# Narrow attentions: queries and keys projected once and laid out by transfers through memory off the chip, VectorE's products kept in the slot that follows

## The edit

Queries and keys are projected once, with plain weights, in two tiles of 128 rows (`t0`, `t1`). ScalarE keeps the high parts, VectorE subtracts the low ones, into `parts`; SyncE writes them to an image in memory off the chip in three transfers (768 KB in all), in the order of 32 rows a head, and reads the image (with constant rows that were written once) back into `heads` (1 MB). The maxima are turned into four rows for each half of a batch (`nm0`, `nm1`), split by ScalarE and VectorE, and put into their rows by two small transfers. GpSimd's work on queries, keys and maxima goes. The repeated scores follow after seven slots in place of three, the products of a batch are made one batch earlier, and the output one later, so that a stage runs from batch -2 to batch 9 in place of -1 to 8. VectorE keeps most products in the slot after the one in which PE makes them; ScalarE keeps both tiles of the values; statistics of finished rows and the next normalisation have slots of their own.

```diff
-NARROW_JOBS = {0: (("nm3", -1), ("oT1", -1), ("t1", 0)), 1: (("v0", 0),), 2: (("nm0", 0), ("oT2", -1), ("t2", 0)), 3: (("v1", 0),),
-               4: (("nm1", 0), ("oT3", -1), ("t3", 0)), 5: (("xT", 1), ("mixT", -1)), 6: (("nm2", 0), ("oT0", 0), ("t0", 1)),
-               7: (("o", -1),)}
+NARROW_JOBS = {0: (("nm1", -1), ("oT3", -2), ("t0", 1)), 1: (("mixT", -2),), 2: (("oT0", -1), ("t1", 1)), 3: (),
+               4: (("nm0", 0), ("oT1", -1), ("o", -2)), 5: (("xT", 2),), 6: (("oT2", -1), ("v0", 1)), 7: (("v1", 1),)}
...
+AT_ONCE = ("oT3", "nm0", "nm1")
...
-LAG = 3
+LAG = 7
...
-NARROW_NUMBER = {job: n for n, job in enumerate(job for b in range(-1, B + 1) for slot in range(PAIRS) for job in narrow_jobs(b, slot))}
+def vector_jobs(b, slot):
+
+    before = (b, slot - 1) if slot else (b - 1, PAIRS - 1)
+    late = [job for job in narrow_jobs(*before) if job[0] not in AT_ONCE] if before[0] >= -2 else []
+    now = [job for job in narrow_jobs(b, slot) if job[0] in AT_ONCE]
+    return [job for job in now if job[0] == "oT3"] + late + [job for job in now if job[0] != "oT3"]
+
+
+NARROW_NUMBER = {job: n for n, job in enumerate(job for b in range(-2, B + 2) for slot in range(PAIRS) for job in narrow_jobs(b, slot))}
...
-    g = b * PAIRS + slot - 5
-    return g // 2 if slot % 2 and 0 <= g < B * PAIRS else None
+    g = b * PAIRS + slot - LAG - 2
+    return g // 2 if g % 2 == 0 and 0 <= g < B * PAIRS else None
...
+    images = [nc.dram_tensor(f"images{t}", (2, P, 4, S), F32).ap() for t in range(2)]
...
+        a.parts = [sb(f"parts{n}_{u}", [P, 4, S], F32R, where) for u in range(2)]
+        a.heads = [[sb(f"heads{n}_{u}{t}", [P, 2, 4, S], F32R, where) for t in range(2)] for u in range(2)]
+        a.v = [sb(f"v{n}_{u}", [P, TT, H, PAD], F32, where) for u in range(3)]
         a.wv_parts, a.wo_parts = ([sb(f"nw{m}_{part}{n}", [P, DC, D], F32R, where) for part in ("hi", "lo")] for m in "vo")
-        a.peaks = sb(f"peaks{n}", [P, 2, 4, TT], F32, where)
-        a.peaks_apart = [sb(f"peaks_apart{n}_{u}", [P, TT, P], F32, where) for u in range(2)]
+        a.peaks = sb(f"peaks{n}", [P, 2, TT, H // 2], F32, where)
...
@@ -668,14 +686,13 @@
 
                 new, old = pair_at(b, slot), pair_at(b, slot, LAG)
                 if new is not None:
-                    if new % 2 == 0:
-                        wait_kept(f"t{slot // 2}", b)
-                        pe.wait_ge(s.k_ones, new // 2 + 1)
+                    if new % 4 == 0:
+                        pe.wait_ge(s.spread[new // 4 % 2], 16 * (b + 1))
                     if new:
                         pe.wait_ge(s.rowmax, new)
                 if old is not None:
-                    if old % 2 == 0:
-                        wait_kept(f"nm{old % PAIRS // 2}", old // PAIRS)
+                    if old % 4 == 0:
+                        pe.wait_ge(s.shifted[old // 4 % 2], 32 * (old // PAIRS + 1))
...
@@ -684,15 +701,15 @@
                     for i in range(2):
                         to = slice(i * 2 * S + tile_ * S, i * 2 * S + (tile_ + 1) * S)
                         if new is not None:
-                            t, r = slot // 2, slice((slot % 2 * 2 + i) * PAD, (slot % 2 * 2 + i + 1) * PAD)
-                            scored = pe.matmul(duo[0][:, to], (a.q, a.q_shift)[part][r, t, at], (a.hi[:, :, 1], a.k_ones)[part][r, t, :],
-                                               start=part == 0, stop=part == 1)
+                            u, t, r = b % 2, slot // 2, slice((slot % 2 * 2 + i) * PAD, (slot % 2 * 2 + i + 1) * PAD)
+                            scored = pe.matmul(duo[0][:, to], a.heads[u][t // 2][r, t % 2, 2 * part, at],
+                                               a.heads[u][t // 2][r, t % 2, 2 * part + 1, :], start=part == 0, stop=part == 1)
                     for i in range(2):
                         to = slice(i * 2 * S + tile_ * S, i * 2 * S + (tile_ + 1) * S)
                         if old is not None:
-                            t, r = old % PAIRS // 2, slice((old % 2 * 2 + i) * PAD, (old % 2 * 2 + i + 1) * PAD)
-                            turned = pe.matmul(duo[1][:, to], (a.hi[:, :, 1], a.k_ones)[part][r, t, at], (a.q, a.q_shift)[part][r, t, :],
-                                               start=part == 0, stop=part == 1)
...
@@ -725,18 +742,20 @@
                 elif name[0] == "t":
                     wait_kept("xT", b)
                     cols = slice(int(name[1]) * P, (int(name[1]) + 1) * P)
-                    product(to[:, 0:S], of_chunk((w.q_hi, w.q_lo), cols), of_chunk(a.xn_parts, slice(0, S)))
+                    product(to[:, S:2 * S], of_chunk((w.q_hi, w.q_lo), cols), of_chunk(a.xn_parts[b % 2], slice(0, S)))
                     if cross:
                         pe.wait_ge(s.src, b + 1)
-                    last = product(to[:, S:2 * S], of_chunk((w.k_hi, w.k_lo), cols), of_chunk(src, slice(0, S)))
+                    last = product(to[:, 0:S], of_chunk((w.k_hi, w.k_lo), cols), of_chunk(src, slice(0, S)))
                 elif name[0] == "v":
                     tokens = slice(int(name[1]) * P, (int(name[1]) + 1) * P)
...
-                    for qt in range(TT):
-                        last = pe.transpose(to[:, qt * P:(qt + 1) * P], a.peaks_apart[n % 2][:, qt, :], ident[:])
+                    n = b * 2 + int(name[2])
+                    pe.wait_ge(s.rowmax, 4 * n + 4)
+                    for half in range(2):
+                        for qt in range(TT):
+                            last = pe.transpose(to[0:H // 4, half * S + qt * P:half * S + (qt + 1) * P],
+                                                a.peaks[:, n % 2, qt, half * 4:half * 4 + 4], ident[:])
                 elif name[:2] == "oT":
...
                 made(last, name, b)
 
             pe.wait_ge(s.w_lo, 1)
-            for b in range(-1, B + 1):
+            for b in range(-2, B + 2):
                 for slot in range(PAIRS):
                     burst(b, slot)
+                    for name, of in narrow_jobs(b, slot):
+                        if name[:2] == "nm":
+                            job(name, of)
                     n = four_at(b, slot)
                     if n is not None:
                         weigh(n)
                     for name, of in narrow_jobs(b, slot):
-                        job(name, of)
+                        if name[:2] != "nm":
+                            job(name, of)
...
+                    t = int(name[1])
                     act.wait_ge(s.made[k], n + 1)
-                    act.activation(a.hi[:, int(name[1])].rearrange("p a n -> p (a n)"), frm[:], ACT.Copy).then_inc(s.hi, 1)
-                elif name == "v0":
+                    if b:
+                        act.wait_ge(s.written[t], 16 * 3 * b)
+                    act.activation(a.parts[t][:, 1:3].rearrange("p a n -> p (a n)"), frm[:], ACT.Copy).then_inc(s.hi, 1)
+                elif name[0] == "v":
                     act.wait_ge(s.made[k], n + 1)
-                    act.activation(a.v[b % 2][:, 0, :, 0:HD1], frm[:, 0:D].rearrange("p (h d) -> p h d", d=HD1),
+                    act.activation(a.v[b % 3][:, int(name[1]), :, 0:HD1], frm[:, 0:D].rearrange("p (h d) -> p h d", d=HD1),
                                    ACT.Copy).then_inc(s.kept[k], 1)
+                elif name[:2] == "nm":
+                    t = int(name[2])
+                    act.wait_ge(s.made[k], n + 1)
+                    if b:
+                        act.wait_ge(s.shifted[t], 32 * b)
+                    act.activation(a.peak_rows[t][0][:], frm[0:H // 4, :], ACT.Copy).then_inc(s.peak_hi, 1)
                 elif name == "xT":
                     act.wait_ge(s.made[k], n + 1)
-                    act.activation(a.xn_parts[0][:].rearrange("p c n -> p (c n)"), frm[:], ACT.Copy).then_inc(s.xn_hi, 1)
+                    act.activation(a.xn_parts[b % 2][0][:].rearrange("p c n -> p (c n)"), frm[:], ACT.Copy).then_inc(s.xn_hi, 1)
                 elif name == "mixT":
                     act.wait_ge(s.made[k], n + 1)
...
@@ -1374,27 +1413,24 @@
             def maxima(g):
 
                 dve.wait_ge(s.scores, g + 1)
-                if g % 2 == 0 and g >= 4:
-                    dve.wait_ge(s.peaks, g // 2 - 1)
-                dve.tensor_reduce(a.peaks[:, g // 2 % 2, g % 2 * 2:g % 2 * 2 + 2, :].rearrange("p i q -> p (i q)"),
-                                  duo[0][:].rearrange("p (q k) -> p q k", k=S), AX, ALU.max, negate=True).then_inc(s.rowmax, 1)
+                if g % 4 == 0 and g >= 8:
+                    k, n = nth_job(f"nm{g // 4 % 2}", g // 8 - 1)
+                    dve.wait_ge(s.made[k], n + 1)
+                dve.tensor_reduce(a.peaks[:, g // 4 % 2, :, g % 4 * 2:g % 4 * 2 + 2].rearrange("p q i -> p i q"),
+                                  duo[0][:].rearrange("p (i q k) -> p i q k", i=2, k=S), AX, ALU.max, negate=True).then_inc(s.rowmax, 1)
 
             def keep(name, b):
                 k, n = nth_job(name, b)
```

(189 more changed lines are left out.)

45 lines of the change are left out of this document (21 added, 24 removed).

## The program it belongs to

```python
def _L0_xattn_ref(xq, xk, xv, Wq, Wk, Wv, Wo, bo):   # xq normalised x, xk = xv = ctx
    q, k, v = proj(xq, Wq), proj(xk, Wk), proj(xv, Wv)          # (8, 256, 16 heads, 16)
    dot = scaling * jnp.einsum('bmhf,bnhf->bhmn', q, k)
    attn = jax.nn.softmax(dot, axis=-1)
    out = jnp.einsum('bhmn,bnhf->bmhf', attn, v)
    return jnp.einsum('bmhf,ehf->bme', out, Wo_hf) + bo
x = x + _L0_xattn_ref(_layernorm(x), ctx_1024, ctx_1024, ...)
x = x + _L1_attn_ref(_layernorm(x), ...)      # the same on q, k, v of x, no bias
```

## Where the time went without the edit

| | |
|---|---|
| time, median of 3 runs | 1293.64 us (1288.68 to 1293.76) |
| the profiled execution: its time, its span | 1291.5 us, 1289.4 us |
| busy, whole span: PE, DVE, ACT, POOL | 1062.1, 902.5, 686.1, 204.2 us |
| 560 to 620 us (second stage), busy: PE, DVE, ACT, POOL | 56.11, 47.77, 33.34, 25.33 us of 60 |
| 950 to 1000 us (fourth stage), busy: PE, DVE, ACT, POOL | 46.82, 39.81, 27.99, 15.56 us of 50 |
| row maxima start, second stage: first, last | 441.2, 628.7 us |
| row maxima start, fourth stage: first, last | 868.1, 1054.4 us |
| last addition to x in the fourth stage starts | 1070.5 us |
| granted PE clock: 430 to 441 us; 441 to 500; 500 to 640 | 0.61; 0.91; 1.00 |

### Profiler output for the unedited kernel

The page is one execution under the profiler, slowest core; times in us unless marked ns, Lnnn a source line. Parts: engine busy times, 40 slices in busy tenths (PEclk is TensorE's granted clock), DMA queues, the critical chain, the costliest instruction groups (busy, mean ns, idle before and its releaser), DMA issues.

```text
span 1289.4 us, 25716 instructions
## 1 busy us (share of the span) xinstructions
PE 1062.1 (82%) x8996; PEld 832.5 (65%) x8996; DVE 902.5 (70%) x2203; ACT 686.1 (53%) x1475; POOL 204.2 (16%) x353
## 2 busy tenths in 40 slices
PE   1899999999997589999869930958999986875997
PEld 1788888888885467777544410846777765654886
DVE  4687778778765478788554689347887876886665
ACT  2586576576565255555553767214555554342443
POOL 1000000000000154444200220003333323220000
PEclk9899999999999699999979975979999997996999
DMA  8000000000003000000000000010000001000000
GB/s 326 1 2 1 0 0 0 0 0 0 0 1 116 0 2 2 2 2 2 2 1 0 0 1 0 0 66 1 2 2 2 2 2 66 1 0 1 17 17 33
DMA packets 6224, 21.57 MB, mean 17 GB/s; under 512 B 1408, under 2 KB 3712, under 8 KB 5120
## 3 DMA queue, kind: packets, MB, share of 16 engines
q1 hardware_dynamic: 6144, 20.48, 4.2%
HBM read 18.38 MB, written 2.10 MB: 16 GB/s over the span
## 4 chain that ended last, share of the span: by engine, by line
PE 54%; DVE 23%; issue 12%; ACT 6%; DVEq 3%; DMA 1%; POOL 0%; SPq 0%; ACTq 0%; POOLq 0%
PE bank L499 22%; PE duo L499 7%; PE duo L688 4%; PE duo L578 4%; DVE peaks L1379 3%; PE duo L815 3%; DVE rowmax L1296 3%; PE bank L624 2%; PE bank L712 2%; ACT hi L1023 2%; PE bank L508 2%; DVE gate L1513 1%; PE bank L603 1%; DVE q L1388 1%; DVE p L1309 1%
## 5 line engine op out<-in xcount | busy, mean ns | idle before, releaser
L1379 DVE TENSOR_REDUCE peaks<-duo 128x4 f32<-128x1024 f32 x128 | 155.9, 1218 | 35.1 <-PE duo L688 35.0
L1016 ACT ACTIVATE pT<-duo 128x1024 f32<-128x1024 f32 x128 | 131.3, 1025 | 86.6 <-PE duo L694 81.1
L993 ACT ACTIVATE p<-duo,rowmax 128x128 f32<-128x128 f32 (+1 forms) x256 | 106.2, 425 | 112.7 <-DVE rowmax L1296 111.8
L1296 DVE TENSOR_REDUCE rowmax<-duo 128x1 f32<-128x128 f32 (+1 forms) x256 | 78.9, 351 | 44.2 <-PE duo L578 43.8
L688 PE MATMUL duo<-hi,q 32*128 32x256 f32 x512 | 81.3, 332 | 26.6 <-DVE peaks L1379 17.4
L1773 POOL TENSOR_SCALAR q_shift<-hi,top_rows 128x256 fp32r<-128x256 f32 x64 | 58.8, 919 | 261.9 <-ACT hi L1023 261.9
L508 PE MATMUL bank<-ident,wide_xn 128*128 128x128 f32 x160 | 31.0, 334 | 74.5 <-DVE wk_lo L1249 27.2
L815 PE MATMUL duo<-downT_w,up 128*128 128x256 f32 x192 | 43.1, 388 | 52.6 <-DVE up L1542 52.6
L688 PEld LDWEIGHTS duo<-hi,q 32*128 32x128 f32 x512 | 51.9, 187 | 47.6 <-issue 22.7
L1023 ACT ACTIVATE hi<-bank 128x512 fp32r<-128x512 f32 x64 | 38.3, 599 | 82.5 <-PE bank L499 82.5
L694 PE MATMUL duo<-q,hi 32*128 32x256 f32 x512 | 79.8, 329 | 1.6 <-DVE q_shift L1397 1.4
(11 more groups left out here) (287 smaller groups left out, 3185.8 us busy)
## 6 DMA issues: line engine op xcount, KB each, us to landing
x<-in_x SPq DMA_DIRECT2D x1, 2048.0 KB, 8.1
ctxT<-in_ctxT SPq DMA_DIRECT2D x1, 2048.0 KB, 8.5
expertT_w<-in_expertT SPq DMA_DIRECT2D x1, 2048.0 KB, 7.8
c_tok<-in_c_tok SPq DMA_DIRECT2D x1, 2048.0 KB, 8.3
out<-y SPq DMA_DIRECT2D x4, 512.0 KB, 2.9
wq<-in_wq SPq DMA_DIRECT2D x1, 1024.0 KB, 10.1
wk<-in_wk SPq DMA_DIRECT2D x1, 1024.0 KB, 12.1
wv<-in_wv SPq DMA_DIRECT2D x1, 1024.0 KB, 14.4
```

Of the source, the lines that this page charges most:

```text
L993: last = act.activation(a.p[:, h % a.p_ring, col:col + nk], bank[SCORES_IN[h]][:, col:col + nk], ACT.Exp, bias=rowmax[:, h, qt:qt + 1], ac ...
L1016: act.activation(a.pT[:, g % 4, :], duo[1][:], ACT.Exp).then_inc(s.exp, 1)
L1296: last = dve.tensor_reduce(rowmax[:, h, qt:qt + 1], bank[SCORES_IN[h]][:, col:col + nk], AX, ALU.max, negate=True)
L1379: dve.tensor_reduce(a.peaks[:, g // 2 % 2, g % 2 * 2:g % 2 * 2 + 2, :].rearrange("p i q -> p (i q)"), duo[0][:].rearrange("p (q k) -> p q ...
```

## A guess before measuring

PE was taken to hold the pace, VectorE close behind. Batches at 20.9 us save 23 us a stage; less 5 us at the start and 5 to 6 at the end, net 13 a stage, 26 for both: 1267 us (1240 to 1296).

## Measured

The edit cost 7.9% of the run time.

The kernel with the change takes 1393.22 us (median of 4 runs, 1389.32 to 1395.85) against 1291.85 us before (4 runs): a ratio of 1.0785, 95% interval 1.0748 to 1.0822. It is slower by 101 us.

The account below looks back on a forecast made before the run.

Parts of the forecast that it names:

- have two slots to land: In each batch, the small transfers that carry the row maxima were given two slots to land.
- the way to the slow side: Maxima transfers queue behind the images, each batch waits 3 us or more, about 1300 us; slower had chance 0.14.
- 14 us of transfers in a batch of 20.9 us: Transfers in one queue move 3.5 MB a batch, taking about 14 us of 20.9.
- a write of an image: At a stage's first burst, writing an image was estimated at 4 us from 512 KB and 2 MB rows.
- The read: At a stage's first burst, reading an image back was estimated at 5 us.
- The start: First burst waits for an image's write and read, partly replacing GpSimd's preparation and weight splits: 5 us later.
- The end: Four more slots of lag, each about 1.5 us, give back 5 to 6 us at a stage's end.
- the work that the change takes off PE and VectorE: Per batch, PE loses two projection products, 2.84 us; VectorE loses 1.8 us and one copy of values.
- 20.9 us a batch in place of 23.9: A batch of eight slots in the two narrow attentions was to fall from 23.9 us to 20.9 us.
- PE's 19.5: After the change PE was to need about 19.5 us a batch.
- nearly level at 18.5 us: VectorE was to need about 18.5 us a batch, maxima of 1.22 us a slot included, nearly level with PE.

## Review

### Why the prediction was wrong

The prediction was 1267 us, 26 us faster; it measured 1393.22 us, 101 us slower.

- **The main cause.** Once a batch PE waited 7 to 8 us (10.2 us in the first) for two transfers of 8 KB that carry the row maxima: 53.8 us of waits in the second stage and 54.5 us in the fourth, against a loss of 101 us. They stood last in SyncE's program: it first waited for the write of an image to land, then issued the read of that image and three more writes. So maxima that were ready at 528.8 us were issued at 532.7 and landed at 539.6. With the order of SyncE's program alone altered, so that the first half's maxima are issued ahead of the images, and with all bytes on the same queue, the kernel took 1296.16 us in one run, and the waits for maxima in the second stage fell to 3.8 us: about 97 of the 101 us are due to that order.
- **The step that failed** was that the small transfers "have two slots to land", and would mostly do so. The prediction named their queueing behind the images as the way to the slow side, but priced it at 3 us or more a batch and 1300 us in all. It added up bytes (14 us of transfers in a batch of 20.9 us) and found room; what counts is the time from "ready" to "landed" through one in-order issuer. That was 10.8 us in the batch looked at: 3.8 us until SyncE came to the maxima, and 6.9 us from the first issue to the last landing, behind the images on the same queue. With no image on its way the same pair took 2.4 us. Nor did the prediction have the price of the clock: after such a wait the granted clock was 0.53 for 4.5 us, which I estimate at 2 us more a batch.
- **A size that was off**: a write of an image was estimated at 4 us, from loads. From the data being ready to the last write's landing it took 8.3 us (521.64 to 529.94): issues of 0.6 us each, and 6.97 us after the last of them. The read, estimated at 5 us, took 5.4. Two writes of 7 us and two reads of 5.4 make 24.8 us when laid end to end, longer than the batch of 20.9 us into which 14 us of transfers were to fit.
- **The start** was to be 5 us later; the first maxima came 11.5 us later after the stage's root, since the write (8.2 us from 440.38) and the read (5.5 us) stand in a row there, 13.7 us in place of the 9 expected, and replace only 1.5 us of GpSimd's work and about 1.1 us of weight splits. This stays in every order that was tried (28.6 to 29.0 us against 17.2).
- **The end** was to be 5 to 6 us later, as four more slots lie between the first scores and their repetition; it was 7.6 us.
- **What held**: the work that the change takes off PE and VectorE is worth what was said, and more. The prediction added up 20.9 us a batch in place of 23.9. With the transfers after the second batch of a stage left out, so that later batches compute on old data, a batch took 19.3 us, and that kernel 1280.88 us (one run). It had added 1.4 us to PE's 19.5, because VectorE was to be nearly level at 18.5 us. These were not needed: the prediction's own terms give VectorE 16.8 us (19.0, less 1.8, less one copy of values of 0.42), and between 524 and 600 us of that run it was busy 16.7 us a batch beside PE's 18.7. With the images moving in the better order a batch took 21.5 us, so the transfers still cost about 2 us a batch, in waits for images. That, and some 19 us at the two ends of each stage (11.5 and 7.6 us in the change), gives back all of the gain: with the better order the change takes 1296 us beside 1293 us of before, no gain that can be seen in one run.
- **What a separate queue does**: with the maxima issued by ScalarE on its own queue the kernel took 1301.78 us, a ratio to before of 1.0057 (1.003 to 1.0085). Some of these transfers still needed 5.4 to 5.8 us, beside 1.8 to 1.9 us with no image on its way: some 4 us come from the image that was being read over the other queue. PE also waited 6.8 us in 150 for exponentials, a wait that the change did not have; that the issues ahead of them on ScalarE cause it is likely but not shown by itself.

### What to carry to other kernels

When data go through memory off the chip, don't ask whether the bytes fit in the time; follow the latest and smallest transfer through the issuing engine's program, and count what that engine waits for and issues ahead of it. A wait for landing in an in-order issuer holds up everything behind it, so what the compute engines need first has to be issued first. And price a longer pipeline at both ends of every stage: here the longer start and end cost about 19 us a stage, against 2.5 us gained in a batch in the better order, and 4.7 us with no transfers in the way.

### What the runs showed of the hardware

The write of an image was slower than its read. The lines below are the shares of the transfer engines (40 equal slices, in tenths) in the kernel with the change, first 440 to 449 us, where the first image is written, then 448.5 to 454.5 us, where it is read and from the last quarter on the second is written:

```profile
DMA  0000000248537216555243555643455422200000
```

```profile
DMA  0000000137790389999998898978997346255545
```

The read holds the 16 engines at 0.8 to 0.9, at 330 to 410 GB/s in most slices; the write stays at 0.2 to 0.6 in most slices, mostly between 100 and 220 GB/s. The Trainium skill, "DMA: Bandwidth & Descriptors", section "Why a DMA increments its semaphore by 16 and not by 1", states that a transfer from SyncE's or ScalarE's queue is spread over the largest number of engines, up to 16, that divides the slowest dimension of both sides. The write's destination has 8 groups of 16 rows as its slowest dimension, which would make 8 engines, a share of 0.5. Most slices lie at or below that, four lie above it (0.6 to 0.8), and no run here changed that dimension, so it is not shown as the cause.

A queue of its own did not free a small transfer from large ones: 5.4 to 5.8 us for 8 KB on ScalarE's queue while an image was read on SyncE's, 6.29 us on the same queue, and 1.8 us with no image on its way. The Trainium skill, "DMA: Bandwidth & Descriptors", section "Queues, rings and completion order", says that the two queues are rings on the same 16 engines, which take turns between them by packets. That both run on the same engines agrees with the 5.4 to 5.8 us. No turn ahead of a read is to be seen here: of a read issued at 554.54 and a small transfer issued at 554.87 on the other queue, the read landed at 560.4 and the small one at 560.66.
